# Keeping the q, k, v weights of the first two units on chip, rounding w2 later, and reordering the SSM products

### Which function is being tuned?

```python
xn = _layernorm(x, axis=-1)
x = x + ssm(xn, a, b, w_out, b_out) + ffn(xn, wqkv, ..., w2, b2)

def ssm(x, a, b, w_out, b_out):
    y = scan(tanh(a), b * x)          # y[t] = tanh(a) * y[t-1] + b * x[t]
    return einsum('btd,ed->bte', y, w_out) + b_out

def _layer(x, ...):                   # ffn: two of these, each with its weights
    h = shift_token(x)
    q, k, v = split(h @ wqkv, 3)      # 8 heads of 64
    q, k = rotary_xpos(l2norm(q) * qs, l2norm(k) * ksc)
    x = x + local_attention(q, k, v) @ wo     # windows of 512, looks one window back
    h = layernorm(shift_token(x)) * lg + lb
    a, g = split(h @ w1 + b1, 2)      # 2730 each
    return x + (a * gelu(g)) @ w2 + b2
```

### Which lines change?

- q, k and v of layer 0 are rounded into SBUF one after the other at the start, v into slot 0 of `stgF` (the buffer of the first layer norm). Units 0 and 1 both read them there; the second loads of q and v for unit 1 are gone. Copies are still written to wqo_b for units 2 and 3.
- The last rounding DMAs of the group on GpSimd (output projection, w_out, first quarter of w1) are issued after step 1 of unit 0, not 4; w2 of layer 0 is rounded after the last y tile and, its second half, after the first w1 product of slot 0.
- SSM products 7 and 8 move ahead of the output projection of unit 0; 30 and 31 stand directly ahead of that of unit 1, where ScalarE now does the softmax sums first. Scans 16 to 31 run at three per two steps, not one per step.
- ScalarE issues the loads of four constants after the first x tile.

```diff
+    def wqkv0(self, r):
+        return self.stgF[:, 0].rearrange('p k n -> p (k n)') if r == 2 else self.wq[:, r, :]
...
 def sp_wq(k, s, g, r):
-    if r == 0 and g >= 1:
-        s.wait_ge(k.mm_q, (g - 1) * 12 + 12)
-    if r == 0 and g == 1:
-        s.wait_ge(k.pc_wqo[0][2], 16)
+    if r == 0:
+        s.wait_ge(k.mm_q, (g - 1) * 12 + (4 if g == 2 else 12))
     if r == 1 and g >= 2:
         s.wait_ge(k.mm_o, (g - 1) * 8 + 8)
+    if r == 0 and g == 2:
+        s.wait_ge(k.pc_wqo[0][0], 16)
...
     sp_wq_keep(k, s, 2)
-    sp_wq(k, s, 1, 0)
-    sp_wq(k, s, 1, 2)
     sp_wq(k, s, 1, 3)
...
-    w = k.wq[:, r % 2, :]
+    w = k.wqkv0(r) if g < 2 else k.wq[:, r % 2, :]
...
+    for n in (7, 8):
+        pe_ssm(k, t, n)
     for m in range(8):
         pe_wo(k, t, 0, m)
...
-        pe_ssm(k, t, 7 + b)
-        if b == 23:
-            pe_ssm(k, t, 31)
+        if b < 21:
+            pe_ssm(k, t, 9 + b)
...
+    for n in (30, 31):
+        pe_ssm(k, t, n)
     for m in range(8):
         pe_wo(k, t, 1, m)
...
 def act_cast_l(k, a, n, kt):
+        if n == 0:
+            a.wait_ge(k.mm_q, 24)
+            a.wait_ge(k.pc_wqo[0][2], 16)
...
 def act_program(k, a):
-    a.dma_start(out=k.identb[:], in_=k.d_identb).then_inc(k.ld_const, 16)
-    a.dma_start(out=k.qsk[:], in_=bass.AP(k.d_qsk.tensor, 0, [[0, 128], [1, NL * 256]])).then_inc(k.ld_qsk, 16)
-    a.dma_start(out=k.ones[:], in_=k.d_ones).then_inc(k.ld_const, 16)
-    a.dma_start(out=k.mask[:], in_=k.d_mask).then_inc(k.ld_const, 16)
...
+        if x == 1:
+            a.dma_start(out=k.identb[:], in_=k.d_identb).then_inc(k.ld_const, 16)
+            a.dma_start(out=k.qsk[:], in_=bass.AP(k.d_qsk.tensor, 0, [[0, 128], [1, NL * 256]])).then_inc(k.ld_qsk, 16)
+            a.dma_start(out=k.ones[:], in_=k.d_ones).then_inc(k.ld_const, 16)
+            a.dma_start(out=k.mask[:], in_=k.d_mask).then_inc(k.ld_const, 16)
...
+    for n in (6, 7):
+        act_ys(k, a, n)
     for b in range(24):
...
-        act_ys(k, a, 6 + b)
+        if b < 22:
+            act_ys(k, a, 8 + b)
...
+    act_lns(k, a, 1, 3)
+    act_r(k, a, 1, 3)
+    act_ln_apply(k, a, 0, 7)
     act_ys(k, a, 30)
     act_ys(k, a, 31)
-    act_ln_apply(k, a, 0, 7)
-    act_lns(k, a, 1, 3)
-    act_r(k, a, 1, 3)
...
-        if 1 <= b < 17:
-            dve_carry(k, v, 15 + b)
-        if b < 16:
-            dve_scan(k, v, 16 + b)
+        if 1 <= b < 12:
+            for n in range(16 + (b - 1) * 3 // 2, 16 + b * 3 // 2):
+                dve_carry(k, v, n)
+        if b < 11:
+            for n in range(16 + b * 3 // 2, 16 + (b + 1) * 3 // 2):
+                dve_scan(k, v, n)
...
 def pool_wq_direct(k, g, r):
-    if r == 2:
-        g.wait_ge(k.mm_q, 4)
-        g.wait_ge(k.pc_wqo[0][0], 16)
...
-        g.dma_start(out=k.wq[:, r % 2, i * 1024:(i + 1) * 1024], in_=src).then_inc(k.ld_wd[r % 2], 16)
+        g.dma_start(out=k.wqkv0(r)[:, i * 1024:(i + 1) * 1024], in_=src).then_inc(k.ld_wd[r], 16)
...
-    pool_wq_direct(k, g, 0)
-    pool_wq_direct(k, g, 1)
+    for r in range(3):
+        pool_wq_direct(k, g, r)
...
-        if i == 4:
-            pool_wq_direct(k, g, 2)
+        if i == 1:
             pool_wqo(k, g, 0, 3)
             pool_wout(k, g)
             pool_w1(k, g, 0, 0)
...
+    for n in range(16, 32):
+        pool_y(k, g, n)
     pool_w2(k, g, 0, 0)
-    for n in range(16, 24):
-        pool_y(k, g, n)
+    pool_tab(k, g, 2)
+    g.wait_ge(k.mm_a, 1)
     pool_w2(k, g, 0, 1)
-    for n in range(24, 32):
-        pool_y(k, g, n)
-    pool_tab(k, g, 2)
```

More of the change, by code:

```diff
@@ L201, in __init__ @@
         self.ld_wq = [sem(f'ld_wq{i}') for i in range(2)]
-        self.ld_wd = [sem(f'ld_wd{i}') for i in range(2)]
+        self.ld_wd = [sem(f'ld_wd{i}') for i in range(3)]
         self.ld_w = [sem(f'ld_w{i}') for i in range(4)]
@@ L430, in sp_wq_keep @@
     dst = bass.AP(k.b_wqo.tensor, r * WQN, [[4096, 128], [1, 4096]])
-    s.dma_start(out=dst, in_=k.wq[:, r % 2, :]).then_inc(k.pc_wqo[0][r], 16)
+    s.dma_start(out=dst, in_=k.wqkv0(r)).then_inc(k.pc_wqo[0][r], 16)
 def wq_ready(k, g, r):
+    if g < 2 and r < 3:
+        return k.ld_wd[r], 64
     if r % 2 == 1:
[L437 to L440, removed]
+        return k.ld_wq[1], 16 * (max(g - 1, 0) * 2 + r // 2)
+    return k.ld_wq[0], 16 * ((g - 2) * 2 + r // 2 + 1)
 def sp_tab(k, s, g):
@@ L1136, in dve_scan @@
     if c >= 1:
-        v.wait_ge(k.v_car, min(max(n - 1, n - 7), 24))
+        v.wait_ge(k.v_car, min(n - 1, 24))
     elif n >= 2:
```

### What did one profiled run look like?

One profiled execution on the slowest core, in us unless ns is written; L12 is line 12 of the kernel. 1 busy time (PEld: TensorE's weight loads), 2 busy tenths in 40 slices (PEclk: granted clock), 3 DMA queues, 4 the chain that ended last, 5 costly groups with the idle time before them and its releaser, 6 DMA issues.

```text
span 1543.4 us, 22187 instructions; the slowest of 8 cores (1529.9 to 1543.4 us)
## 1 busy us (share of the span) xinstructions
PE 1427.8 (93%) x7040; PEld 641.2 (42%) x7040; DVE 709.3 (46%) x1342; ACT 623.4 (40%) x878; POOL 264.9 (17%) x223
## 2 busy tenths in 40 slices
PE   3658777999999999999999999999999999998988
PEld 2323333444444434444444444444444344443534
DVE  4758555464345624463446334653456243521312
ACT  5655355524533353434352555245333533300110
POOL 3646350031002100121012100310021002021020
PEclk7879889999999999999999999999999999999999
DMA  9899998756954599448975797462444337766663
GB/s 206 214 160 168 131 134 161 190 153 164 168 147 129 174 166 185 130 143 198 176 168 150 179 168 173 121 196 87 115 138 125 110 97 198 213 207 204 178 231 109
DMA packets 107264, 249.50 MB, mean 162 GB/s; under 512 B 33684, under 2 KB 43284, under 8 KB 103312
## 3 DMA queue, kind: packets, MB, share of 16 engines
q1 hardware_dynamic: 63856, 203.51, 45.4%
q0 software_dynamic: 42576, 44.12, 22.7%
q10 hardware_dynamic: 720, 0.46, 0.1%
HBM read 276.27 MB, written 54.52 MB: 214 GB/s over the span
## 4 chain that ended last, share of the span: by engine, by line
PE 80%; DMA 13%; ACT 2%; issue 2%; DVE 2%; POOL 1%; SPq 0%; DVEq 0%; ACTq 0%; POOLq 0%
PE psF L738 21%; PE psF L718 18%; PE psF L721 18%; PE psX L616 8%; DMA big<-w_b 4%; PE psX L679 4%; DMA ssm<-big 4%; PE psX L648 3%; PE psX L667 2%; PE psF L667 2%; DMA big<-x 1%; DMA wqo_b<-wq 1%; PE psF L593 1%; PE psX L751 1%; DMA wq<-wqo 1%
## 5 line engine op out<-in xcount | busy, mean ns | idle before, releaser
L738 PE MATMUL psF<-big 128*128 128x512 bf16 (+1 forms) x1408 | 342.0, 383 | 6.6 <-DMA big<-w_b 6.6
L718 PE MATMUL psF<-stgF,big 128*128 128x512 bf16 (+1 forms) x1408 | 334.0, 380 | 9.9 <-DMA big<-w_b 6.9
L721 PE MATMUL psF<-stgF,big 128*128 128x512 bf16 (+1 forms) x1408 | 332.6, 379 | 0.0
L1286 DVE SCALAR_TENSOR_TENSOR big<-psF,cols,gel 128x512 bf16<-128x512 f32 (+1 forms) x176 | 132.1, 750 | 362.7 <-PE psF L721 271.9
L980 ACT ACTIVATE gel<-psF,cols 128x512 bf16<-128x512 f32 (+1 forms) x176 | 120.3, 684 | 269.1 <-PE psF L718 268.5
L954 ACT ACTIVATE tmp<-psX,ebias 128x1024 bf16<-128x1024 f32 (+3 forms) x152 | 159.3, 1048 | 155.3 <-PE psX L648 154.9
L721 PEld LDWEIGHTS psF<-stgF,big 128*128 128x128 bf16 (+1 forms) x1408 | 138.0, 98 | 166.0 <-issue 0.2
L718 PEld LDWEIGHTS psF<-stgF,big 128*128 128x128 bf16 (+1 forms) x1408 | 135.0, 98 | 165.1 <-issue 18.8
L738 PEld LDWEIGHTS psF<-big 128*128 128x128 bf16 (+1 forms) x1408 | 126.1, 98 | 185.6 <-issue 67.2
L1255 DVE TENSOR_TENSOR tmp<-tmp,mask 128x256 bf16<-128x256 bf16 (+1 forms) x152 | 54.7, 360 | 208.9 <-ACT tmp L954 208.6
L1485 POOL TENSOR_SCALAR ri<-ss 128x8 f32<-128x8 f32 x64 | 16.4, 256 | 712.2 <-DVE ss L1214 712.1
(11 more groups left out here) (122 smaller groups left out, 1313.1 us busy)
## 6 DMA issues: line engine op xcount, KB each, us to landing
big<-w_b SPq DMA_DIRECT2D x336, 256.0 KB
big<-w_b SPq DMA_DIRECT2D x64, 672.0 KB
wq<-wqo_b SPq DMA_DIRECT2D x27, 1024.0 KB, 7.9
w_b<-w1p POOLq DMA_DIRECT2D x8, 2730.0 KB, 94.4
w_b<-w2p POOLq DMA_DIRECT2D x4, 2730.0 KB, 88.7
big<-x SPq DMA_DIRECT2D x16, 512.0 KB, 8.2
wq<-x SPq DMA_DIRECT2D x4, 2048.0 KB, 13.8
out<-wq SPq DMA_DIRECT2D x16, 512.0 KB, 4.1
```

Source lines behind the costliest of these rows:

```text
L718: ins = t.matmul(k.psF[0:ln, b + 1, :], w[:, (8 + kt) * ln:(9 + kt) * ln], k.stgF[:, f % 2, kt, :], start=kt == 0, stop=kt == 7)
L721: ins = t.matmul(k.psF[0:ln, b, :], w[:, kt * ln:(kt + 1) * ln], k.stgF[:, f % 2, kt, :], start=kt == 0, stop=kt == 7)
L738: ins = t.matmul(k.psF[:, m % 2, :], k.wring(n)[0:ln, j * 128:(j + 1) * 128], k.hid(j)[0:ln, :], start=j == 0, stop=j == NJ - 1)
L1286: v.scalar_tensor_tensor(k.hid(j)[0:ln, :], k.psF[0:ln, 2 * (j % 2), :], k.cols[0:ln, col:col + 1], k.gel[0:ln, j % 2, :], ALU.add, ALU.mu ...
```

### What were the times without the change?

| | |
|---|---|
| time, median of 3 runs | 1548.2 us (1548.16 to 1551.57) |
| the profiled execution: time / span of its slowest core | 1545.15 us / 1543.4 us |
| TensorE matmul busy | 1427.8 us, 93% of the span |
| VectorE / ScalarE / GpSimd busy | 709.3 / 623.4 / 264.9 us |
| chain that ended last | PE 80%, DMA 13%, ACT 2%, issue 2%, DVE 2% |
| HBM read / written | 276.27 / 54.52 MB |

### Did it help?

The kernel now needs 0.64% less time.

The changed kernel takes 0.9936 of the time before (95% interval 0.9909 to 0.9964): 0.64% faster, 9.9 us of 1548.2 (1548.2 x 0.0064), where 26 us were forecast. Its median over all six runs is 1555.96 us, because in three of them one die ran at a lower granted clock and took 1570.9 to 1789.74 us; the ratio and all that follows rest on the other three (1535.1, 1538.98 and 1541.02 us), which lie inside the forecast range.

What follows compares the result with a forecast made beforehand. TensorE's order, not DMA, was taken to set the pace in the first 263 us. 18.7 + 9 + 4 + 4 - 5 - 3 - 2 gave about 26 us saved: 1522 us, range 1503 to 1542 us.

Steps and rivals of the forecast that it cites:

- The waits for the v weights and for the second load of q go, 18.7 us: Before the feed-forward blocks: TensorE's wait for v weights (8.4 us) and for q fetched again for unit 1 (10.3 us) vanish.
- 4 to 6 us lost at the start, for the early load of v and the late constants: At the start: v weights load among the first x tiles, DMA at 0.88, and constants issue later; 4 to 6 us lost.
- 8 to 10 us of the SSM products' wait, by moving w2: SSM products wait 20.8 us for copies whose buffers stores hold; w2 rounding no longer sharing DMA saves 8 to 10 us.
- 2 to 4 us lost, since SSM products 7 and 8 ahead of the first output projection wait for the second SSM store: At unit 0's output projection: products 7 and 8 placed ahead bind it to the second SSM store; 2 to 4 us lost.
- 2 us lost where w2 is rounded beside the w1 loads: In 263 to 378 us, DMA at 0.65: rounding w2 beside the w1 loads is allowed 2 us of loss.
- 4 us from SSM products 30 and 31 ahead of the output projection of unit 1: At unit 1's output projection: products 30 and 31 go into the 4.8 us wait for od, saving 4 us.
- 4 us from a higher clock, with fewer gaps: In 57 to 87 and 176 to 263 us: fewer gaps raise the granted clock; half of 8 us taken.
- The rival, that DMA bounds the whole front: DMA, not order, bounds the front: removed waits return at x loads and stores, late w2 starves first tiles; 1556 us; slower 0.07.

### Why the direction was right and the size wrong

The main cause of the measured gain is the later rounding of w2: done alone in the kernel before it gives 0.9921 of the time (0.9892 to 0.995), as much as the whole change with its 0.9936, and the change without it is slower than the kernel before (1.0054, interval 1.0027 to 1.0081). All else in the change, the kept weights above all, comes to nothing or less in sum, because what the kept weights save at the start is lost there on the x tiles: attention of unit 0 begins 11.0 us later (98.0 against 87.0 us). Even with the rounding, the constants and the load of v put back to their old places, the kept weights and the new order add no more than 3.4 us to what w2 alone gives (1528.0 and 1531.4 us, intervals that overlap).

- **"The waits for the v weights and for the second load of q go, 18.7 us": removed, but the saving did not pass.** Both waits are gone from the trace, and yet the first q, k, v product of unit 1 begins at 104.6 us, 99.7 before (medians of the cores). The size was also read from one core, the slowest: there the second load of q was waited for 10.3 us; over the eight cores that wait is 3.6 to 10.3, with a median of 6.5.
- **"4 to 6 us lost at the start, for the early load of v and the late constants": the step that failed.** It priced two things, of which one costs nothing and the other more than its price, and left out a third at least as large. The change also issues the rounding of the output projection, w_out and a quarter of w1 at 47 us and not at 59 (GpSimd's timeline), while the x tiles are still loading. An x tile then lands in 13.1 us and not in 8.2, VectorE's wait for x goes from 11.5 to 23.6 us, and VectorE's rope (the rotation of q and k) and TensorE behind it stand. With the constants first in both, putting the rounding back to its old place takes 8.6 us off the wait for x (26.6 to 18.0) and is worth 9.2 us in time (1536.29 to 1527.1 us on one chip); with the constants late it is 4 us by the ratios (0.9936 to 0.9910), whose intervals overlap. Loading v later as well takes another 7.3 us off the wait for x (to 10.7), against which stands a wait of 7.8 us for v itself; what that gives in time is not told apart (0.9911 and 0.9895). The late constants, put back alone, change nothing: the fifth x tile comes sooner, and the tiles after it are waited for longer.
- The Trainium skill, in "DMA: Bandwidth & Descriptors", section "Queues, rings and completion order", says that each DMA engine takes turns, packet by packet, between the queues that have work for it. The traces agree as far as they go, though no run shows the turns themselves: with more work in GpSimd's queue at the time (the load of v and the rounding) an x tile lands in 13.1 us and not 8.2, and with w2 rounded early in the changed kernel an SSM store in 10.2 and not 7.3.
- **"8 to 10 us of the SSM products' wait, by moving w2": right in the sum, and only in part by w2.** The wait fell from 20.8 to 10.4 us on the profiled core, stores land in 7.3 and not in 10.5 us. Over the eight cores (medians) it is 21.2 before, 15.6 with w2 moved alone, 13.0 in the changed kernel with w2 put back, and 10.0 with both: w2 takes 3.0 to 5.6 us of it, the new order of products and scans the rest. But w2 gave more than this wait: from the first score of unit 1 to its output projection it takes 82.5 us with w2 put back and 76.9 without (87.2 before).
- **"2 to 4 us lost, since SSM products 7 and 8 ahead of the first output projection wait for the second SSM store": not seen.** Products 6, 7 and 8 run without a gap (6.85 us) after one wait of 5.01 us; before, product 6 alone waited 8.56 us there.
- **"2 us lost where w2 is rounded beside the w1 loads": not lost.** In the changed kernel the first w1 tiles wait longest when w2 is rounded early (7.1 us on core 3, 1.5 with it late); the second early half is issued at 196.3 us and lands at least 91.7 us later, so it is still under way then. And the part from the first w1 product to the end is 1265.1 us, 1269.9 with w2 put back and 1268.0 in the kernel before.
- **"4 us from SSM products 30 and 31 ahead of the output projection of unit 1": right.** The wait for od, the attention output that the projection reads, is 0.3 us, 4.8 before.
- **"4 us from a higher clock, with fewer gaps": right later, wrong at the start.** From the first score of unit 1 to the first w1 product the granted clock is 0.98, 0.91 before; what that gave is inside the stretch and was not separated. At the start there were more gaps: groups of products behind a wait ran at a granted clock of 0.50, and TensorE was busy 51.4 us for the work ahead of the first attention, 47.4 before. So about 4.0 of the 11.0 us lost there are slower products and not waits.
- **The rival, that DMA bounds the whole front, was half right.** At the start it held: all that was saved there, and 4.9 us more, came back as waits for x and as slower products behind them. It did not hold to the end, since moving w2 out of the front did shorten it. A trace of it is left in the best start: with v, constants and rounding all placed as before and only the second loads gone from it, attention of unit 0 begins 4.2 us sooner than with v early, and the first w1 product at the same time (255.2 and 254.7 us), behind its own loads.

From the first q, k, v product of unit 1 to the end the forecast was 12 us (9, 4 and 4 gained, 3 and 2 lost); the profiled executions give 12.1 (spans 7.2 us shorter, 1534.5 to 1527.3, and that product 4.9 us later). This agreement is in part luck, since the two losses did not come, and w2's worth lies partly outside the wait it was read from. Up to that product the forecast was 13.7 us gained (18.7 less 5); measured are 4.9 lost. The whole miss is in the start.

What stays open: what the denser scans and the new order of the SSM products give by themselves, and whether loading v late, at its old place, is faster than loading it at the start (0.9895 and 0.9911, intervals that overlap).

### What carries over to other kernels?

Here, with the DMA engines 0.88 to 0.99 busy at the start, a wait that was removed by loading sooner came back on transfers that were needed sooner still. So list all transfers that the diff issues earlier, also those moved along by the way, and look at which loads are in flight there. What is not needed for long (here w2, rounded from 160 us on and first used at 375 in the kernel before) is the better thing to move, and later. Read a wait on all cores before it goes into a sum: the profiled core is the slowest, and its waits can be the long ones (10.3 us for q, where the median is 6.5).

### What did the runs show that was not expected?

- One small move of a group of DMA issues, three steps of unit 0 earlier, costs 9.2 us at the end, over 1200 us later (with the constants first: issued at 43 and not at 62 us, each on the slowest core).
- The same two rounding transfers of w2 take 118.6 us (median) to land amid other rounding and 48.7 us later on; the w1 quarters ahead of them went from 113.6 to 86.7 us as well.
- With the w2 halves gone, the DMA share from 216 to 256 us falls from 0.89 to 0.48 on core 3, and TensorE is still busy only 32.31 of these 40 us (31.11 before). Its waits there are 3.4 us for ScalarE's copies of SSM results, 3.3 for VectorE and 0.9 for ScalarE's exponentials; none of those copies waits for a store any more, where before they waited 5.9 us.
